# Attention and gated mixing in one kernel: steps of eight heads instead of four, with the score banks arranged by block and parity

## The chip, the cores and the metric

The kernel runs on one core of a Trainium2 chip. The metric is the time on the device in microseconds (us) of one execution. The engines are named as the profile names them: PE (TensorE) multiplies and transposes and writes into PSUM, DVE (VectorE) and ACT (ScalarE) read PSUM and work on what stands in it, POOL (GpSimd) works on SBUF alone, SP issues the transfers. PSUM is eight banks of 128 partitions by 512 float32 values. Each engine carries out its own instructions in their order and waits on semaphores for the others.

## The reference

For each of 16 batches of 256 tokens by 128 features: a layer norm, causal attention with 16 heads of 64, a gated channel mix beside it, and the sum of both with the input.

```python
xn = _layernorm(x, axis=-1)
# attention, H = 16 heads, D = 64
qkv = jnp.einsum('bse,ehd->bshd', xn, qkv_w) + qkv_b
q, k, v = jnp.split(qkv, 3, axis=-1)
logits = jnp.einsum('bqhd,bkhd->bhqk', q, k) / sqrt(64)
logits = jnp.where(causal_mask, logits, large_negative)
attn = jnp.einsum('bhqk,bkhd->bqhd', jax.nn.softmax(logits, axis=-1), v)
attn_out = jnp.einsum('bqhd,hde->bqe', attn, out_w) + out_b
# channel mix
x_prev = jnp.concatenate([zeros, xn[:, :-1, :]], axis=1)
xr = mu_r * xn + (1.0 - mu_r) * x_prev
xk = mu_k * xn + (1.0 - mu_k) * x_prev
r = jax.nn.sigmoid(jnp.einsum('btc,dc->btd', xr, W_r))
k_act = jnp.square(jax.nn.relu(jnp.einsum('btc,dc->btd', xk, W_k)))
return x + attn_out + r * jnp.einsum('btc,dc->btd', k_act, W_v)
```

## The kernel before

The work runs in steps of four heads, so four steps make a batch and 64 the kernel. `c` counts steps, `s.t` is the step inside its batch (0 to 3). Batches 1 to 14 run in one hardware loop, `run`; the first batch with its lead-in and the last with its drain are written out. The order on each engine is written by hand: `step_work` of each engine is what it does in one step, and nothing else orders it.

Tokens are cut into two blocks of 128 queries. The first block of a head needs 128 columns of scores, the second 256 (`CAUSAL` = 384 columns of one bank for a head). A head's way is spread over steps:

- step s: PE writes its scores into `ps_head[k]` (L492; both halves of a pair of heads, each on 64 rows of the array). DVE takes them out with scale, mask and row maximum, one instruction for each block (L741). ACT takes the exponential and its sum, again one for each block (L664). DVE inverts the sums (L751), and DVE (heads 0 and 2, L758) or POOL (heads 1 and 3, L352) multiplies the probabilities.
- step s+1: PE transposes the probabilities back into the same bank `ps_head[k]` (L506), once the new scores have been read out of it. DVE (heads 0, 2, 3, L767) or ACT (head 1, L674) copies the 384 columns to SBUF.
- step s+2: PE multiplies them with the values into the bank `ps_attn` (L547, each head on 64 columns of the array).
- step s+3: ACT and DVE split that bank into a high and a low part (L680, L770), and PE adds its out-projection to `ps_out` (L424 of `split_product`), which collects all eight pairs of a batch.

Between these stand the jobs of the batch, which take turns in the last two banks, `ps_side[0]` and `ps_side[1]`: eight query-key projections (`qk`, six multiplications of 256 columns each), four value projections (`v`, three of 512 columns), the transpose of the next normed input (`xT`) and the two stages of the mix (`mix_rk`, `mix_v`). A table gives each step its jobs:

```python
JOBS = ((("qk", 2), ("qk", 3), ("v", 0), ("v", 1)),
        (("qk", 4), ("qk", 5), ("qk", 6), ("mix_rk",)),
        (("qk", 7), ("v", 2), ("v", 3), ("xT",)),
        (("qk", 0), ("qk", 1), ("mix_v",)))
```

Job i uses bank i % 2, and waits until its former user's result has been taken out by ACT (for `mix_v` by DVE). On PE a step is: scores, jobs 0 and 1, out-projection, job 2, four transposed heads, job 3, values of two steps ago. On DVE it is: heads 0 and 1 out of their banks, the split of `ps_attn` (for values that PE finished at the end of the step before), heads 2 and 3, then the work of the batch and the copies. So the eight banks are four for heads, one for values, one for the out-projection and two for jobs.

## Time and profile before

| | |
|---|---|
| median of 3 runs | 506.3 us (506.04 to 506.36) |
| profiled execution, its own time | 506.1 us |
| its span, first to last instruction | 504.3 us |
| PE busy | 498.5 us (99%), 4377 instructions |
| DVE busy | 433.0 us (86%) |
| ACT busy | 432.2 us (86%) |
| POOL busy | 227.5 us (45%) |
| exponentials (L664), 512 | 229.5 us, 453 ns each |
| scores out of the banks (L741), 512 | 156.9 us, 353 ns each |
| copies of transposes on DVE (L767), 191 | 97.0 us, 547 ns each |

The time of an execution is 1.8 us longer than its span. The matmuls are pipelined: the length that the profile gives for one overlaps the next, so its share of busy time is an upper bound, and the distance from one start to the next is what a matmul costs. The same holds in part for DVE and ACT, whose instructions overlap by some tens of nanoseconds. Some matmul records are missing from the page's counts. The granted clock of PE is 1.00 for the whole span, that is 2.4 GHz.

### The profile page before, as it was taken

The numbers are of one execution on the slowest core, as the hardware profiler recorded it, in microseconds if no ns is written. First come the engines' busy times: TensorE is split into PE (matmuls) and PEld (weight loads), VectorE is DVE, ScalarE is ACT, GpSimd is POOL, SyncE is SP. The second block draws the span as 40 slices with busy tenths as digits, with TensorE's granted clock in tenths as the row PEclk, the third lists the DMA queues.
The fourth block names the chain that finished last, engine by engine and source line by source line (L and its number), as shares of the span: only waits on it lengthen the run. The fifth ranks groups of instructions, "written<-read, shape, count | busy, mean of one in ns | idle before, by whom it ended". The sixth has DMA issues, their size and how long they took to land.

```text
span 504.3 us, 16411 instructions
## 1 busy us (share of the span) xinstructions
PE 498.5 (99%) x4377; PEld 429.4 (85%) x4377; DVE 433.0 (86%) x2266; ACT 432.2 (86%) x1542; POOL 227.5 (45%) x420
## 2 busy tenths in 40 slices
PE   8999999999999999999999999999999999999997
PEld 7878888888888888888888888888888888888886
DVE  5998898898888888898888988988888988988876
ACT  5898898898898988988988988988989889889884
POOL 5774435354453444425444353544524444254441
DMA  6000000101001010010100001010010100100000
GB/s 213 14 2 2 23 10 0 31 0 31 0 0 31 0 31 0 0 31 0 31 0 21 10 0 31 0 31 0 0 31 0 31 0 0 31 0 21 3 22 12
DMA packets 11599, 8.78 MB, mean 17 GB/s; under 512 B 1472, under 2 KB 11072, under 8 KB 11584
## 3 DMA queue, kind: packets, MB, share of 16 engines
q1 hardware_dynamic: 11008, 8.59, 5.6%
q8 instruction: 7, 0.11, 0.1%
q10 hardware_dynamic: 576, 0.01, 0.1%
q14 instruction: 8, 0.07, 0.0%
HBM read 6.50 MB, written 2.10 MB: 17 GB/s over the span
## 4 chain that ended last, share of the span: by engine, by line
PE 96%; DVE 2%; issue 1%; ACT 1%; DMA 0%; POOL 0%; DVEq 0%; ACTq 0%; POOLq 0%
PE ps_side L424 32%; PE ps_head L492 19%; PE ps_attn L547 18%; PE ps_head L506 17%; PE ps_out L424 9%; PE ps_side L441 1%; DMA x_in<-x 0%; PE ps_side L547 0%; ACT qk L640 0%; DVE scores L741 0%; DVE probsT L767 0%; DVE xn L827 0%; DVE probs L758 0%; PE ps_out L537 0%; ACT probs L664 0%
## 5 line engine op out<-in xcount | busy, mean ns | idle before, releaser
L664 ACT ACTIVATE probs<-scores,neg_top 128x128 f32<-128x128 f32 (+1 forms) x512 | 229.5, 453 | 60.5 <-DVE neg_top L741 60.5
L352 POOL TENSOR_TENSOR probs<-probs,inv_total 128x128 f32<-128x128 f32 (+1 forms) x256 | 124.3, 506 | 232.0 <-DVE inv_total L751 232.0
L741 DVE CUSTOM_DVE_ANT_0 scores<-ps_head,mask 128x128 f32<-128x128 f32 (+1 forms) x512 | 156.9, 353 | 33.0 <-issue 32.9
L640 ACT ACTIVATE qk<-ps_side,bias 128x256 f32<-128x256 f32 x256 | 104.6, 460 | 0.7 <-PE ps_side L424 0.7
L767 DVE COPY probsT<-ps_head 128x384 f32<-128x384 f32 x191 | 97.0, 547 | 7.4 <-PE ps_head L506 4.0
L492 PE MATMUL ps_head<-qk 64*128 64x256 f32 (+1 forms) x1024 | 101.1, 337 | 0.6 <-ACT probsT L674 0.3
L664 ACT ACTIVATION_READ_ACCUMULATOR probs<-scores,neg_top 128x1 f32 x512 | 100.0, 195 | 0.0
L492 PEld LDWEIGHTS ps_head<-qk 64*128 64x128 f32 x1024 | 83.3, 187 | 17.6 <-issue 10.8
L547 PE MATMUL ps_attn<-probsT,v 128*64 128x256 f32 x992 | 94.3, 332 | 0.1
L506 PE MATMUL ps_head<-ident,probs 128*128 128x128 f32 x768 | 94.3, 273 | 0.0
L506 PEld LDWEIGHTS ps_head<-ident,probs 128*128 128x128 f32 x768 | 86.6, 141 | 4.5 <-issue 0.2
L547 PEld LDWEIGHTS ps_attn<-probsT,v 128*64 128x64 f32 x992 | 61.4, 136 | 30.9 <-DVE probsT L767 5.7
L758 DVE TENSOR_SCALAR probs<-probs,inv_total 128x128 f32<-128x128 f32 (+1 forms) x256 | 77.0, 343 | 2.9
L424 PE MATMUL ps_side<-xnT_hi,wq_hi 128*128 128x256 f32 x128 | 42.6, 333 | 0.6 <-ACT qk L640 0.5
L741 DVE DVE_READ_ACCUMULATOR2_ANT neg_top<- 128x1 f32 x512 | 42.6, 83 | 0.0
L770 DVE TENSOR_TENSOR attnT_lo<-ps_attn,attnT_hi 128x512 fp32r<-128x512 f32 x62 | 42.5, 686 | 0.0
L751 DVE RECIPROCAL inv_total<-total 128x2 f32<-128x2 f32 x256 | 40.0, 156 | 0.2 <-ACT probs L664 0.2
L680 ACT CAST attnT_hi<-ps_attn 128x512 fp32r<-128x512 f32 x62 | 36.9, 595 | 1.3 <-PE ps_attn L547 1.1
L424 PE MATMUL ps_out<-attnT_hi,wo_hi 128*128 128x256 f32 x128 | 37.9, 296 | 0.0
L424 PE MATMUL ps_side<-xnT_lo,wk_hi 128*128 128x256 f32 x128 | 36.0, 281 | 0.0
L424 PE MATMUL ps_side<-xnT_lo,wq_hi 128*128 128x256 f32 x128 | 36.0, 281 | 0.0
L424 PE MATMUL ps_out<-attnT_hi,wo_lo 128*128 128x256 f32 x128 | 36.0, 281 | 0.0
(115 smaller groups left out, 861.1 us busy)
## 6 DMA issues: line engine op xcount, KB each, us to landing
x_in<-x SPq DMA_DIRECT2D x16, 128.0 KB, 2.1
x_res<-xT SPq DMA_DIRECT2D x16, 128.0 KB, 2.2
outT<-y SPq DMA_DIRECT2D x16, 128.0 KB, 1.8
wqkv<-qkv_w SPq DMA_DIRECT2D x4, 384.0 KB, 6.0
wo<-out_w SPq DMA_DIRECT2D x1, 512.0 KB, 8.6
mix_wr<-w_r SPq DMA_DIRECT2D x1, 64.0 KB, 7.0
mix_wk<-w_k SPq DMA_DIRECT2D x1, 64.0 KB, 6.4
mix_wv<-w_v SPq DMA_DIRECT2D x1, 64.0 KB, 6.1
```

The costliest lines, as they stand in the source:

```text
L352: last = pool.tensor_tensor(block_probs, block_probs, inv_total[:, k, b:b + 1].to_broadcast([P, width]), ALU.mult)
L424: mm = pe.matmul(out, weights[a], acts[b], start=first and n == 0, stop=last and n == len(parts) - 1)
L492: mm = pe.matmul(ps_head[2 * j + n][:, cols], qk[at, pair, b * P:(b + 1) * P], qk[at, pair, TOKENS:TOKENS + (b + 1) * P], start=True, stop ...
L506: mm = pe.transpose(ps_head[k][:, cols], probs[:, u.t % 2, k, cols], ident[:])
L547: mm = pe.matmul(out[at, queries], v[:, b, h * D:(h + 1) * D], probsT[:, u.t % 2, 2 * j + n, cols], start=(b == 0), stop=(b == QB - 1))
L640: last = act.activation(qk[:, p, cols], out[:, cols], ACT.Identity, bias=bias[:, n, p:p + 1])
L664: last = act.activation(probs[:, s.t % 2, k, cols], scores[:, k, cols], ACT.Exp, bias=neg_top[:, k, b:b + 1], scale=-1.0, accum_out=total[ ...
L741: last = dve.tensor_tensor_reduce(scores[:, k, cols], ps_head[k][:, cols], mask[:, cols], -D ** -0.5, HIGHEST, ALU.add, ALU.min, neg_top[: ...
L751: dve.reciprocal(inv_total[:, k, :], total[:, k, :]).then_inc(inv_done, 1)
L758: last = dve.tensor_scalar(block_probs, block_probs, inv_total[:, k, b:b + 1], None, ALU.mult)
L767: dve.tensor_copy(probsT[:, u.t % 2, k, :], ps_head[k][:, 0:CAUSAL]).then_inc(probsT_dve, 1)
L770: dve.tensor_tensor(attnT_lo[:, u.slot(), cols], out, attnT_hi[:, u.slot(), cols].bitcast(F32), ALU.subtract).then_inc(attnT_split, 1)
```

## The change

The steps have eight heads: two steps make a batch. A step now is `first_step_of_batch` or `second_step_of_batch` on each engine, and the table of jobs is gone; each job has its place and its bank in these functions.

- The six banks `ps_bank` hold the scores by block and parity: banks 0 to 3 the second blocks (256 columns) of two heads each, (0,2), (1,3), (4,6), (5,7); banks 4 and 5 the first blocks (128 columns) of four heads each. All 512 columns are used. PE writes all second blocks and then all first blocks.
- DVE takes the scores out in quads of four heads of one block (`QUADS`). One inversion serves a quad. Copies are of a whole bank, 512 columns: four a step on DVE, two on ACT, in place of six of 384 on DVE and two on ACT for the same eight heads.
- The values of the eight heads two steps ago no longer have a bank of their own. PE computes them straight behind the scores, two pairs into `ps_side[0]` and two into `ps_side[1]`, and the jobs follow in the same banks. Before its first job in each bank PE waits for the split of that bank on ACT and DVE (`attnT_split`).
- Nor has the out-projection a bank: each step's takes its turn in `ps_side[0]`, and the two halves of a batch are added on DVE (`half_out`, then `y`), one instruction more a batch.
- Four jobs that stood ahead of the first scores of a batch are now `qk` 0 to 3 (it was 0 and 1).

```diff
-STEPS = 4
+STEPS = 2
...
+SECOND, FIRST = 1, 0
+BANKS = tuple((SECOND, (k, k + 2)) for k in (0, 1, 4, 5)) + tuple((FIRST, (n, n + 2, n + 4, n + 6)) for n in (0, 1))
+DVE_BANKS = (0, 2, 3, 4)
+ACT_BANKS = (1, 5)
+QUADS = ((SECOND, 0), (SECOND, 4), (FIRST, 0), (FIRST, 4))
+QUAD = 4
...
             # PE
+            def score_work(s):
+                if s.batch():
+                    banks_free(s, (0, 1))
+                    score_blocks(s, SECOND, (0, 1))
+                    banks_free(s, (2, 3))
+                    score_blocks(s, SECOND, (2, 3))
+                    banks_free(s, (4, 5))
+                    score_blocks(s, FIRST, (0, 1))
+                    score_blocks(s, FIRST, (2, 3))
...
+            def values_ready(u):
+                for n in (DVE_BANKS[-1], ACT_BANKS[-1]):
+                    wait(pe, copied(n), u.copies(n))
+                wait(pe, v_ready, u.v(2 * u.t + 1))
+            def pv_half(u, i):
+                for j in (0, 1):
+                    mm = pv_pair(u, 2 * i + j, ps_side[i], j * TOKENS)
+                mm.then_inc(pv_done, 1)
...
+            def first_step_of_batch(s):
+                u = s.back(2)
+                score_work(s)
+                if u.batch():
+                    values_ready(u)
+                    pv_half(u, 0)
+                    pv_half(u, 1)
+                turn_bank(s, 0)
+                if u.batch():
+                    wait(pe, attnT_split, u.halves(0))
+                qk_work(s, 4, 0)
+                turn_bank(s, 1)
+                if u.batch():
+                    wait(pe, attnT_split, u.halves(1))
+                qk_work(s, 5, 1)
+                turn_bank(s, 2)
+                wait(pe, qk_ready, s.qk(4))
+                qk_work(s, 6, 0)
+                turn_bank(s, 3)
+                wait(pe, qk_ready, s.qk(5))
+                qk_work(s, 7, 1)
+                turn_bank(s, 4)
+                wait(pe, qk_ready, s.qk(6))
+                if u.batch():
+                    wait(pe, half_out_done, s.count(1, -1))
+                    out_work(u, ps_side[0])
+                turn_bank(s, 5)
+                wait(pe, qk_ready, s.qk(7))
+                v_work(s, 0, 1)
+                if u.batch():
+                    wait(pe, half_out_done, s.count(1, 0))
+                v_work(s, 1, 0)
...
+            def second_step_of_batch(s):
+                u = s.back(2)
+                score_work(s)
+                if u.batch():
+                    values_ready(u)
+                    wait(pe, v_ready, s.v(1))
+                    pv_half(u, 0)
+                    pv_half(u, 1)
+                turn_bank(s, 0)
+                if u.batch():
+                    wait(pe, attnT_split, u.halves(0))
+                else:
+                    wait(pe, v_ready, s.v(1))
+                v_work(s, 2, 0)
+                turn_bank(s, 1)
+                if u.batch():
+                    wait(pe, attnT_split, u.halves(1))
+                elif s.batch():
+                    pe.wait_ge(bo_done, 1)
+                v_work(s, 3, 1)
+                turn_bank(s, 2)
+                wait(pe, v_ready, s.v(2))
+                xT_work(s)
+                if s.number() == -1:
+                    products_of_zeros(WARM_UP[1])
+                wait(pe, v_ready, s.v(3))
+                mix_rk_work(s)
+                turn_bank(s, 3)
+                if s.batch(1):
+                    wait(pe, xnT_hi_done, s.count(1, 2))
+                if u.batch():
+                    out_work(u, ps_side[0])
+                if s.batch():
+                    wait(pe, relu_done, s.count(1, 1))
+                qk_work(s, 0, 1, ahead=1)
+                turn_bank(s, 4)
+                if u.batch():
+                    wait(pe, y_done, s.count(1, 0))
+                elif s.number() == -1:
+                    pe.wait_ge(xnT_done, 1)
+                qk_work(s, 1, 0, ahead=1)
+                turn_bank(s, 5)
+                if s.batch(1):
+                    wait(pe, qk_ready, s.qk(0, ahead=1))
+                mix_v_work(s)
+                if s.batch(1):
+                    wait(pe, qk_ready, s.qk(1, ahead=1))
+                    qk_work(s, 2, 0, ahead=1)
...
-                if s.batch():
-                    for j in range(PAIRS_PER):
-                        score_pair(s, j)
-                side_work(s, 0)
-                side_work(s, 1)
-                out_work(s)
-                v_bias_work(s, 0)
-                side_work(s, 2)
-                v_bias_work(s, 1)
-                for k in range(GROUP):
-                    turn_head(s, k)
-                side_work(s, 3)
-                if s.number() == -2:
-                    products_of_zeros(WARM_UP[1])
-                pv_work(s)
...
             # ACT
+            def first_step_of_batch(s):
+                exp_blocks(s, SECOND, range(0, 6))
+                attn_hi(s, 0)
+                exp_blocks(s, SECOND, (6,))
+                attn_hi(s, 1)
+                exp_blocks(s, SECOND, (7,))
+                qk_out(s, 4, 0)
+                copy_bank(s, 1)
+                exp_blocks(s, FIRST, (0,))
+                qk_out(s, 5, 1)
+                exp_blocks(s, FIRST, (1, 2))
+                qk_out(s, 6, 0)
+                exp_blocks(s, FIRST, (3,))
+                qk_out(s, 7, 1)
+                exp_blocks(s, FIRST, (4, 5))
+                copy_bank(s, 5)
+                exp_blocks(s, FIRST, (6,))
+                if s.number() != 0:
+                    v_out(s, 0, 1)
+                exp_blocks(s, FIRST, (7,))
+                if s.number() != 0:
+                    v_out(s, 1, 0)
...
+            def second_step_of_batch(s):
+                exp_blocks(s, SECOND, range(0, 6))
+                attn_hi(s, 0)
+                exp_blocks(s, SECOND, (6,))
+                attn_hi(s, 1)
+                exp_blocks(s, SECOND, (7,))
+                v_out(s, 2, 0)
+                copy_bank(s, 1)
+                exp_blocks(s, FIRST, (0,))
+                v_out(s, 3, 1)
+                xT_out(s)
+                mix_rk_out(s)
+                exp_blocks(s, FIRST, (1, 2, 3, 4))
+                qk_out(s, 0, 1, ahead=1)
+                exp_blocks(s, FIRST, (5,))
+                qk_out(s, 1, 0, ahead=1)
+                copy_bank(s, 5)
+                exp_blocks(s, FIRST, (6,))
+                qk_out(s, 2, 0, ahead=1)
+                qk_out(s, 3, 1, ahead=1)
+                exp_blocks(s, FIRST, (7,))
...
             # DVE
+            def top_quad(s, q):
+                if s.batch():
+                    b, first = QUADS[q]
+                    wait(dve, scores_done, s.quads(q if b == SECOND else len(QUADS) - 1))
+                    wait(dve, exp_done, s.back(1).quads(q))
+                    dve.memset(clear[:, q:q + 1], 0.0)
+                    for k in range(first, first + QUAD):
+                        bank, cols = place(k, b)
+                        dve.tensor_tensor_reduce(scores[:, k, BLOCK_COLS[b]], ps_bank[bank][:, cols],
+                                                 mask[:, BLOCK_COLS[b]], -D ** -0.5, HIGHEST, ALU.add, ALU.min,
+                                                 neg_top[:, b, k:k + 1]).then_inc(masked_done, 1)
...
+            def split_attn(s, i):
+                u = s.back(2)
+                if u.batch():
+                    wait(dve, attnT_hi_done, u.halves(i))
+                    attn_lo(ps_side[i][:], i, slice(0, 2 * TOKENS))
...
+            def half_output(s, out):
+                if s.batch(-1):
+                    wait(dve, out_done, s.back(2).outs())
                     wait(dve, residue_done, s.count(1, 0))
+                    dve.scalar_tensor_tensor(out=half_out[:], in0=out[:, 0:TOKENS], scalar=bo_all[:, 0:1],
+                                             in1=rest[:], op0=ALU.add, op1=ALU.add).then_inc(half_out_done, 1)
+            def whole_output(s, out):
+                if s.batch(-1):
+                    wait(dve, out_done, s.back(2).outs())
+                    wait(dve, half_out_done, s.count(1, 0))
                     wait(dve, y_free, s.count(16, 0))
-                    dve.scalar_tensor_tensor(out=y[:], in0=ps_out[:, 0:TOKENS], scalar=bo_all[:, 0:1],
-                                             in1=rest[:], op0=ALU.add, op1=ALU.add).then_inc(y_done, 1)
...
+            def scores_in(s):
+                top_quad(s, 0)
+                invert_quad(s.back(1), 3)
+                top_quad(s, 1)
+                norm_quad(s.back(1), 3)
+                top_quad(s, 2)
+                top_quad(s, 3)
+            def first_step_of_batch(s):
+                scores_in(s)
+                split_attn(s, 0)
+                split_attn(s, 1)
+                copy_bank(s, 0)
+                invert_quad(s, 0)
+                norm_quad(s, 0)
+                copy_bank(s, 2)
+                residue(s)
+                mixed_input(s)
+                invert_quad(s, 1)
+                norm_quad(s, 1)
+                copy_bank(s, 3)
+                statistics(s)
+                copy_bank(s, 4)
+                half_output(s, ps_side[0])
+                invert_quad(s, 2)
+                norm_quad(s, 2)
+                normalise(s)
...
+            def second_step_of_batch(s):
+                scores_in(s)
+                split_attn(s, 0)
+                split_attn(s, 1)
+                copy_bank(s, 0)
+                invert_quad(s, 0)
+                norm_quad(s, 0)
+                copy_bank(s, 2)
+                invert_quad(s, 1)
+                norm_quad(s, 1)
+                split_x(s)
+                copy_bank(s, 3)
+                whole_output(s, ps_side[0])
+                copy_bank(s, 4)
+                invert_quad(s, 2)
+                norm_quad(s, 2)
+                gate(s)
```

PE, inside the loop: before, the end of one step and the start of the next (L506 transposes of a head, L424 a value projection, L547 the values, L492 the scores; L265 is the loop's register work).

```order
L506 MATMUL ps_head<-ident,probs 128x128 x3
L265 REGISTER_ALU
L424 MATMUL ps_side<-wv_hi,xnT_hi 128x512
L424 MATMUL ps_side<-wv_lo,xnT_hi 128x512
L424 MATMUL ps_side<-wv_hi,xnT_lo 128x512
L547 MATMUL ps_attn<-probsT,v 64x256 x2
L547 MATMUL ps_attn<-probsT,v 64x128 x2
L547 MATMUL ps_attn<-probsT,v 64x256 x2
L547 MATMUL ps_attn<-probsT,v 64x128 x2
L265 REGISTER_ALU
L492 MATMUL ps_head<-qk 128x256 x2
L492 MATMUL ps_head<-qk 128x128 x2
```

PE, inside the loop: now, the values behind the scores of a batch's second step (L495 the values, L486 the transposes of a bank, L437 value projections into the same two banks as the values; L257 register work). Ahead of these rows stand 16 matmul instructions of scores and half of the values.

```order
L495 MATMUL ps_side<-probsT,v 64x256 x2
L495 MATMUL ps_side<-probsT,v 64x128 x2
L495 MATMUL ps_side<-probsT,v 64x256 x2
L495 MATMUL ps_side<-probsT,v 64x128 x2
L257 REGISTER_ALU
L486 MATMUL ps_bank<-ident,probs 128x128 x4
L437 MATMUL ps_side<-wv_hi,xnT_hi 128x512
L437 MATMUL ps_side<-wv_lo,xnT_hi 128x512
L437 MATMUL ps_side<-wv_hi,xnT_lo 128x512
L257 REGISTER_ALU
L486 MATMUL ps_bank<-ident,probs 128x128 x4
L437 MATMUL ps_side<-wv_hi,xnT_hi 128x512
```

The values moved from the end of a step, behind all jobs, to its start, ahead of all jobs, and into the banks that the jobs use.

DVE, inside the loop: before, around the split of the values (L770), with heads taken out of their banks (L741) on either side.

```order
L741 ISA scores,neg_top<-ps_head,mask 128x128
L741 ISA neg_top 128x1
L741 ISA scores,neg_top<-ps_head,mask 128x256
L741 ISA neg_top 128x1
L265 ISA
L770 TENSOR_TENSOR attnT_lo<-ps_attn,attnT_hi 128x512
L265 REGISTER_ALU x2
L739 MEMSET clear 128x1
L741 ISA scores,neg_top<-ps_head,mask 128x128
L741 ISA neg_top 128x1
L741 ISA scores,neg_top<-ps_head,mask 128x256
L741 ISA neg_top 128x1
```

DVE: now, the last quads of the scores (L860), the splits (L890) and the first copy of a bank (L887).

```order
L860 ISA neg_top 128x1
L860 ISA scores,neg_top<-ps_bank,mask 128x128
L860 ISA neg_top 128x1
L860 ISA scores,neg_top<-ps_bank,mask 128x128
L860 ISA neg_top 128x1
L257 ISA
L890 TENSOR_TENSOR attnT_lo<-ps_side,attnT_hi 128x512
L257 REGISTER_ALU
L890 TENSOR_TENSOR attnT_lo<-ps_side,attnT_hi 128x512
L257 ISA
L887 COPY probsT<-ps_bank 128x2x256
L870 RECIPROCAL inv_total<-total 128x4
```

The split stood behind two heads of four and now stands behind all eight, sixteen instructions that take scores out.

## Rows read from the trace of the kernel before

**Rows 1.** The page, part 4: the chain that ended last, by engine.

```profile
PE 96%; DVE 2%; issue 1%; ACT 1%; DMA 0%; POOL 0%; DVEq 0%; ACTq 0%; POOLq 0%
```

**Rows 2.** Busy time by engine, one batch; the columns are in its first row.

```profile
core 0: us, PE busy (x) PEld busy (x) DVE busy (x) ACT busy (x) POOL busy (x), PEclk, DMA share, GB/s
190.24:220.86 30.62, 30.62 (x274) 26.38 (x272) 26.65 (x142) 26.82 (x98) 13.55 (x24) 1.00 0.05 13
```

**Rows 3.** Timeline of PE, batch 6: start, length, engine, line, op, tiles, count.

```profile
202.85 1.47 PE L506 MATMUL ps_head<-ident,probs 128*128 128x128 f32 x12
204.08 0.36 PE L424 MATMUL ps_side<-x_mix_hi,mix_w_hi 128*128 128x256 f32 x1
204.28 0.28 PE L424 MATMUL ps_side<-x_mix_lo,mix_w_hi 128*128 128x256 f32 x1
...
204.75 0.28 PE L424 MATMUL ps_side<-x_mix_hi,mix_w_lo 128*128 128x256 f32 x1
204.96 1.52 PE L547 MATMUL ps_attn<-probsT,v 128*64 128x256 f32 x16
206.41 1.58 PE L492 MATMUL ps_head<-qk 64*128 64x256 f32 x16
207.92 0.38 PE L424 MATMUL ps_side<-xnT_hi,wq_hi 128*128 128x256 f32 x1
208.14 0.28 PE L424 MATMUL ps_side<-xnT_lo,wq_hi 128*128 128x256 f32 x1
208.26 0.28 PE L424 MATMUL ps_side<-xnT_hi,wq_lo 128*128 128x256 f32 x1
```

**Rows 4.** Timeline of DVE in the step that starts at 206.41.

```profile
207.39 0.28 DVE L741 CUSTOM_DVE_ANT_0 scores<-ps_head,mask 128x128 f32<-128x128 f32 x1 [1.20 <-issue]
...
207.60 0.42 DVE L741 CUSTOM_DVE_ANT_0 scores<-ps_head,mask 128x256 f32<-128x256 f32 x1
...
207.95 0.16 DVE L751 RECIPROCAL inv_total<-total 128x2 f32<-128x2 f32 x1
208.03 0.29 DVE L741 CUSTOM_DVE_ANT_0 scores<-ps_head,mask 128x128 f32<-128x128 f32 x1
...
208.59 0.69 DVE L770 TENSOR_TENSOR attnT_lo<-ps_attn,attnT_hi 128x512 fp32r<-128x512 f32 x1
...
210.51 0.55 DVE L758 TENSOR_SCALAR probs<-probs,inv_total 128x128 f32<-128x128 f32 x2
210.98 0.16 DVE L751 RECIPROCAL inv_total<-total 128x2 f32<-128x2 f32 x1
```

**Rows 5.** Timeline of two engines, where PE waits for the split of the values.

```profile
223.20 0.69 DVE L770 TENSOR_TENSOR attnT_lo<-ps_attn,attnT_hi 128x512 fp32r<-128x512 f32 x1
...
223.94 0.39 PE L424 MATMUL ps_out<-attnT_hi,wo_hi 128*128 128x256 f32 x1
224.16 0.28 PE L424 MATMUL ps_out<-attnT_lo,wo_hi 128*128 128x256 f32 x1
```

**Rows 6.** Timeline of ACT in the step that starts at 206.41.

```profile
208.96 0.82 ACT L640 ACTIVATE qk<-ps_side,bias 128x256 f32<-128x256 f32 x2
209.68 0.40 ACT L664 ACTIVATE probs<-scores,neg_top 128x128 f32<-128x128 f32 x1
...
210.06 0.50 ACT L664 ACTIVATE probs<-scores,neg_top 128x256 f32<-128x256 f32 x1
...
210.56 0.57 ACT L646 COPY v<-ps_side 128x512 f32<-128x512 f32 x1
```

**Rows 7.** Timeline of POOL, the low part of the mixed input.

```profile
229.00 1.40 POOL L381 TENSOR_TENSOR x_mix_lo<-x_mix,x_mix_hi 128x512 fp32r<-128x512 f32 x1
```

**Rows 8.** Timeline of PE: first scores, and those of batches 1 and 15.

```profile
9.16 1.65 PE L492 MATMUL ps_head<-qk 64*128 64x256 f32 x16 [0.29 <-ACT qk L640]
...
37.20 0.49 PE L492 MATMUL ps_head<-qk 64*128 64x256 f32 x2
...
465.77 0.49 PE L492 MATMUL ps_head<-qk 64*128 64x256 f32 x2
```

773 lines of the change are left out of this document (350 added, 423 removed).

## The prediction

> **What bounds the kernel now.** I read the page's chain first. PE carries 96% of it, and nothing else more than 2% [rows 1]. Then the windows of one batch in mid-run: PE is busy for all of its 30.62 us, DVE for 26.65, ACT for 26.82, POOL for 13.55 [rows 2]. The fourteen batches from the second to the fifteenth take (465.77 - 37.20)/14 = 30.61 us each [rows 8], so one batch stands for all. The next question was whether PE works or only looks busy. The timeline of PE answers by the starts: matmuls of 256 columns follow each other by 0.12 us, with no hole between the kinds of work except about 0.1 us where the kind changes [rows 3]. So PE is bound by its own work. DVE and ACT have 4.0 and 3.8 us a batch to spare, which is not much, and a wait of PE for either goes straight into the time.
>
> **What PE gains.** The multiplications and transposes are the same in number. What falls is the number of changes between scores (64 rows of the array), values (64 columns) and full-array work. From a 256-column job to the values 0.21 us pass instead of 0.12, so 0.09 extra. Four heads' scores take 1.51 us to the next job, and that job's second matmul comes 0.22 behind its first instead of 0.12. With about 0.1 inside the 1.51 I put 0.2 on leaving the scores, and 0.1 on going from values to scores [rows 3]. That is 0.4 to 0.5 us a step, once in each of four steps before and of two now: 0.9 us a batch less. Jobs now alternate with transposes six times a step, which costs nothing: 12 transposes take 1.23 us up to the job and its second matmul is 0.08 late, 1.31 in all, or 0.109 each, and the return to transposes shows no gap [rows 3]. Without any wait a batch would be 30.6 - 0.9 - 0.1 (the wait in [rows 5], below) = 29.6 us.
> The Trainium skill says the same of these gaps (TensorEngine Tiling (Array Packing), Key Properties): a change of tiling mode, not of tile alone, drains the engine. The trace agrees with about 0.1 us a change; followed alone, the rule makes the changed kernel faster, which is the second rival below.
>
> **What the change adds: a wait of PE for DVE in each step.** T is the start of a step's scores.
> - DVE can start on the scores 0.98 us behind them now (206.41 to 207.39) [rows 3, 4]. The signal now comes after the second blocks of four heads instead of both blocks of two, by my estimate 0.2 later: T + 1.2.
> - Taking out a second block costs 0.35 us, a first block 0.21 (207.60 to 207.95, 207.39 to 207.60). Eight of each: 4.5. An inversion 0.08. The normalisation of two first blocks: a first and a second block take 0.47 (210.51 to 210.98), so 0.4 for two first ones. The split itself 0.69 [rows 4]. Sum: T + 6.85, and PE starts 0.05 after a split ends (223.20 + 0.69 = 223.89 to 223.94) [rows 5]: T + 6.9.
> - PE gets there sooner. Scores of eight heads are 2 x 1.3 us, values 2 x 1.3, four transposes 0.44, changes 0.5: T + 6.15. It waits 0.75 us, and everything else on PE is queued behind the waiting job. DVE's split stood behind two heads before, for values finished a step earlier; now it stands behind eight heads whose scores PE has only just written, so DVE cannot be ahead. This is a loop: scores, DVE, split, the rest of PE's step, next scores.
> - The rest of the first step: four qk jobs 4 x 6 x 0.118 = 2.83, five banks of transposes 2.18, out-projection 12 x 0.118 = 1.42, two value jobs 6 x 0.24 = 1.4 (512 columns at twice the pitch of 256, an estimate): 7.85. After a wait the second matmul comes 0.22 instead of 0.12 behind (223.94, 224.16) [rows 5]: 0.1 more. Step one is at least 14.85.
> - The second step's rest: two value jobs 1.4, input transpose 0.22, mix 0.71 and 0.35, out-projection 1.42, four qk 2.83, five banks 2.18: 9.1. DVE comes to its scores a little late, because the step before ends with the normed input, which waits for POOL's square root, queued behind the split of the mixed input (1.40 us for its low part) [rows 7]. The bounds of that lateness are 0 and about 1; I take 0.25. Step two is at least 6.9 + 0.25 + 9.1 + 0.1 = 16.35.
>
> So the loop alone gives 31.2 us a batch, more than now, though PE has 0.9 less to do.
>
> **Waits for ACT.** The banks of jobs are now also those of values and out-projections, and each job waits for ACT to empty the bank. ACT takes 0.72 us for a qk result, 0.38 for the exponential of a first block, 0.50 for a second [rows 6], and about 0.47 for a bank of 512 columns (estimate, from the 0.57 length of the copy of v less the overlap). Following it from the end of the first qk job (T + 7.75): result out at 8.5, bank copy 8.95, exponential 9.35, result 10.05, two exponentials 10.8, result out at 11.65 with its tail. PE wants that bank for the out-projection at T + 11.6. So this is a tie, 0 to 0.3 us, and 0.1 for the restart. Likewise I find 0.2 before the second value job, 0.35 before the mix in step two (the copy of the fourth v stands behind a bank copy and an exponential) and 0.25 before the third qk of the next batch. Each is uncertain by itself: together 0 to 3 us, and I take 1.0, the sum of those found. A batch is then 32.2 us.
> The Trainium skill (Perfetto Trace Analysis, Optimizing Scalar/DVE Operations) says that larger operations help an engine that is saturated, and that one which is not, but causes bubbles elsewhere, wants its instructions broken up. By [rows 2] neither DVE nor ACT is full, so the rule speaks against this change, as the wait above does. The fewer copies and inversions make DVE's day shorter by about 1 us a batch, but none of them stands before the split, so the loop does not get shorter.
>
> **Start, end and sum.** First scores: 9.16 us [rows 8] and two more qk jobs ahead of the last of them, 10.6. Batch 0 took 28.0 (37.20 - 9.16); it now has no values and no out-projection in it, but ACT has eight heads' exponentials (8 x 0.88) and four results (2.9) in its first step before PE can go on: 13.4 and 13.6, 27. Fourteen batches at 32.2: 450.8. From the start of batch 15 it takes 504.3 - 465.77 = 38.5 now [rows 8]. Then: first step 15.2; second step without the next batch's jobs, 17.0 - 3.0 = 14; and behind it values 2.8, transposes 2.6, out-projection 1.4, values 2.8, splits and out-projection 2, output 0.4, transfer 2, in all 14: 43.3. The pipeline drains eight heads at a time, and less of that lies beside other work. Sum 10.6 + 27 + 450.8 + 43.3 = 531.7, and 1.8 around the span: 533 us, against 506.1 of the profiled execution, which is 0.2 under the median of 506.3. That is 5% slower.
>
> **Rivals.**
> 1. The loop holds, but ACT is never late. A batch is 31.2, the end 1 shorter: 10.6 + 27 + 436.8 + 42.3 + 1.8 = 518 us. For it: each ACT wait is near a tie. Against: there are four or five of them, in an order that gives ACT fixed places.
> 2. The other side, faster: the drains of the array fall by half and the wait for the split isn't there, because PE takes as long to the first job as DVE does. A batch is 29.6, the end 2.8 shorter: 10.6 + 27 + 414.4 + 40.5 + 1.8 = 494 us. It decides from the point where DVE's 6.9 us of scores and split fit into PE's 6.15, so it needs 0.75 us that I have put wrongly: scores taken out faster in a row of equals, or PE slower through sixteen matmuls in a row. Equal with now needs a batch of about 30.3. Against it are the starts in [rows 4], which leave no air between them.
> 3. ACT binds: its queue is in order, a late result delays exponentials, these delay transposes. A batch of 34: 10.6 + 27 + 476 + 43.3 + 1.8 = 559 us. For it: 26.8 busy of 30.6 and bigger bursts [rows 2]. Against: it would still have 7 us idle a batch.
>
> **How the numbers follow.** Forecast 0.57, rival 1 0.20, rival 2 0.14, rival 3 0.09. The predicted time is 533. The range of 504 to 550 reaches through rival 1 towards rival 2, and part of the way to rival 3. Without rival 2 it would be 516 to 550. A measurement of this kernel can tell a change of about 0.2% (1 us) from none. Faster 0.14, with all of rival 2; within 0.2% is a narrow place between rivals 1 and 2, 0.03; slower 0.83.
>
> **What would show it.** In the changed profile: idle time before the first job behind the values (`qk` and `v` into `ps_side`), released by DVE `attnT_lo`, 0.6 to 1 us in each of about 30 steps; starts of the scores alternating by about 15.2 and 17.0 us; PE's share falling to about 93 to 95%; smaller waits released by ACT's results. The prediction is wrong if the first job follows the transposes without a gap, or if scores come every 14.8 us on average, as rival 2 has it. The step from PE's 6.15 to DVE's 6.9 is the one that I would doubt first.

## The result, and the profile after

| | before | after |
|---|---|---|
| median | 506.2 us (506.0 to 506.4, 4 runs) | 559.3 us (557.7 to 559.6, 4 runs) |
| ratio | | 1.104 (95% interval 1.102 to 1.107) |
| span of the profiled execution | 504.3 us | 557.5 us |
| first scores | 9.2 | 11.6 |
| batch 0, start of scores to start of scores | 28.0 | 33.8 |
| each of the fourteen batches behind it | 30.6 | 33.4 (the first 33.8) |
| from the scores of batch 15 to the end | 38.5 | 44.1 |

The change costs 10%; the forecast was 5% (533 us), and the time lies outside the range of 504 to 550. The page of the changed kernel (its first lines, two of its slices by engine, the chain):

```profile
span 557.5 us, 16038 instructions
...
PE 509.3 (91%) x4377; PEld 433.3 (78%) x4377; DVE 471.3 (85%) x1964; ACT 447.8 (80%) x1542; POOL 232.7 (42%) x420
...
PE   8789998999999899998999999899998999999988
...
PEclk9789999999999999999999999999999999999999
...
DVE 37%; PE 25%; issue 19%; POOL 9%; ACT 9%; DVEq 1%; ACTq 0%; POOLq 0%
```

DVE leads the chain where PE had 96% of it [rows 1]. The windows of batch 6, its first step, its second step and both, with the columns of [rows 2]:

```profile
212.83:229.10 16.27, 14.84 (x131) 12.43 (x131) 14.48 (x63) 13.98 (x50) 6.98 (x12) 1.00 0.00 0
229.10:246.24 17.14, 16.10 (x143) 13.88 (x142) 14.58 (x59) 13.84 (x48) 6.91 (x14) 1.00 0.08 23
212.83:246.24 33.41, 30.94 (x273) 26.31 (x272) 29.06 (x122) 27.82 (x97) 13.89 (x24) 1.00 0.04 12
```

The third number of a row is PE's busy time, the fifth DVE's. PE has 2.5 us a batch with nothing to do. DVE does 20 instructions fewer than before and is busy for 29.06 us instead of 26.65: not the shorter day that the prediction gave it. Where PE waits, from its timeline (start, length, line, and in brackets the idle time ahead with what ended it):

```profile
212.83 2.89 PE L447 MATMUL ps_bank<-qk 64*128 64x256 f32 x32
215.65 2.82 PE L495 MATMUL ps_side<-probsT,v 128*64 128x256 f32 x32
...
219.95 0.38 PE L437 MATMUL ps_side<-xnT_hi,wq_hi 128*128 128x256 f32 x1 [0.89 <-DVE attnT_lo L890]
...
225.12 0.36 PE L437 MATMUL ps_side<-attnT_hi,wo_hi 128*128 128x256 f32 x1 [0.25 <-ACT qk L746]
...
228.21 0.50 PE L437 MATMUL ps_side<-wv_hi,xnT_hi 128*128 128x512 f32 x1 [0.29 <-DVE half_out L952]
...
235.99 0.51 PE L437 MATMUL ps_side<-wv_hi,xnT_hi 128*128 128x512 f32 x1 [0.66 <-DVE attnT_lo L890]
...
238.98 0.39 PE L437 MATMUL ps_side<-x_mix_hi,mix_w_hi 128*128 128x256 f32 x1 [0.24 <-ACT v L755]
```

The loop that was forecast is there: with T = 212.83 the first job runs at T + 7.12 after a wait of 0.89 (forecast T + 6.9, wait 0.75), in the second step at T + 6.89 after 0.66. Two of the other signs were off: the steps take 16.27 and 17.14 us where I had named 15.2 and 17.0, so nearly all of the miss of a batch lies in its first step, and PE's share is 91%, not 93 to 95%. Had I stopped here, the loop would have been the explanation.

What had not been costed stands on DVE and POOL at the same moment. First the timeline of DVE, then that of POOL:

```profile
220.93 0.17 DVE L870 RECIPROCAL inv_total<-total 128x4 f32<-128x4 f32 x1
221.13 1.43 DVE L878 TENSOR_SCALAR probs<-probs,inv_total 128x256 f32<-128x256 f32 x2
222.55 0.69 DVE L887 COPY probsT<-ps_bank 128x512 f32<-128x512 f32 x1
```

```profile
221.18 1.24 POOL L353 TENSOR_TENSOR probs<-probs,inv_total 128x256 f32<-128x256 f32 x2 [4.04 <-DVE inv_total L870]
```

One inversion of four heads releases both engines together, and DVE's two normalisations take 1.43 us. The groups by shape put it in one number, first for the kernel before, then for the kernel after. The columns are busy us, mean ns of one, idle us ahead:

```profile
L758 DVE TENSOR_SCALAR probs<-probs,inv_total 128x256 f32<-128x256 f32 x128 | 45.4, 355 | 0.0
```

```profile
L878 DVE TENSOR_SCALAR probs<-probs,inv_total 128x256 f32<-128x256 f32 x128 | 91.4, 753 | 2.3
L887 DVE COPY probsT<-ps_bank 128x512 f32<-128x512 f32 x128 | 86.7, 680 | 11.1 <-PE ps_bank L486 11.1
```

The same normalisation of 256 columns took 355 ns and takes 753. The second line, DVE's copies of a bank out of PSUM, is used at the end.

### The profile page after: what moved, and what is told of

Read it like the earlier page. It is cut to its first block, busy times and chain, and to the rows that moved or that the text cites. A ratio compares the mean times of both kernels' runs of the same rounds, so it can differ in the third digit from the quotient of the medians.

```text
span 557.5 us, 16038 instructions
## 1 busy us (share of the span) xinstructions
PE 509.3 (91%) x4377; PEld 433.3 (78%) x4377; DVE 471.3 (85%) x1964; ACT 447.8 (80%) x1542; POOL 232.7 (42%) x420
## 4 chain that ended last, share of the span: by engine, by line
DVE 37%; PE 25%; issue 19%; POOL 9%; ACT 9%; DVEq 1%; ACTq 0%; POOLq 0%
DVE scores L860 17%; PE ps_side L437 17%; DVE probs L878 5%; DVE attnT_lo L890 4%; ACT qk L746 4%; ACT probs L722 3%; POOL probs L353 3%; PE ps_bank L447 3%; DVE neg_top L860 3%; POOL x_mix_hi L369 3%; DVE x_mix L909 2%; DVE probsT L887 2%; POOL rstd L379 2%; PE ps_bank L486 2%; ACT v L755 1%
## 5 line engine op out<-in xcount | busy, mean ns | idle before, releaser
L353 POOL TENSOR_TENSOR probs<-probs,inv_total 128x256 f32<-128x256 f32 (+1 forms) x256 | 127.5, 519 | 299.8 <-DVE inv_total L870 299.8
L860 DVE CUSTOM_DVE_ANT_0 scores<-ps_bank,mask 128x128 f32<-128x128 f32 (+1 forms) x512 | 149.6, 353 | 10.7 <-issue 10.7
L878 DVE TENSOR_SCALAR probs<-probs,inv_total 128x256 f32<-128x256 f32 (+1 forms) x256 | 129.8, 547 | 3.4
L486 PE MATMUL ps_bank<-ident,probs 128*128 128x128 f32 x768 | 116.1, 275 | 0.1
L486 PEld LDWEIGHTS ps_bank<-ident,probs 128*128 128x128 f32 x768 | 88.3, 140 | 10.2 <-DVE neg_top L860 4.8
L887 DVE COPY probsT<-ps_bank 128x512 f32<-128x512 f32 x128 | 86.7, 680 | 11.1 <-PE ps_bank L486 11.1
L447 PE MATMUL ps_bank<-qk 64*128 64x128 f32 (+1 forms) x1024 | 94.9, 336 | 0.0
L447 PEld LDWEIGHTS ps_bank<-qk 64*128 64x128 f32 x1024 | 82.5, 191 | 13.8 <-issue 5.5
L495 PE MATMUL ps_side<-probsT,v 128*64 128x256 f32 x1000 | 88.3, 329 | 0.3 <-issue 0.3
L495 PEld LDWEIGHTS ps_side<-probsT,v 128*64 128x64 f32 x1000 | 62.8, 137 | 22.0 <-issue 0.4
L437 PE MATMUL ps_side<-xnT_hi,wq_hi 128*128 128x256 f32 x128 | 44.9, 351 | 21.3 <-DVE attnT_lo L890 13.5
L437 PEld LDWEIGHTS ps_side<-xnT_hi,wq_hi 128*128 128x128 f32 x128 | 24.1, 188 | 29.6 <-issue 19.0
L437 PE MATMUL ps_side<-wv_hi,xnT_hi 128*128 128x512 f32 x64 | 31.6, 494 | 15.0 <-DVE attnT_lo L890 9.9
L860 DVE DVE_READ_ACCUMULATOR2_ANT neg_top<- 128x1 f32 x512 | 42.3, 83 | 0.0
L890 DVE TENSOR_TENSOR attnT_lo<-ps_side,attnT_hi 128x512 fp32r<-128x512 f32 (+1 forms) x63 | 40.3, 679 | 1.7 <-ACT attnT_hi L740 1.0
L437 PE MATMUL ps_side<-attnT_hi,wo_hi 128*128 128x256 f32 x124 | 37.5, 302 | 3.6 <-ACT qk L746 3.6
## 6 DMA issues: line engine op xcount, KB each, us to landing
wo<-out_w SPq DMA_DIRECT2D x1, 512.0 KB, 8.6
```

The lines of the kernel that those rows point to most:

```text
L353: last = pool.tensor_tensor(block_probs, block_probs, inv_total[:, b, k:k + 1].to_broadcast([P, width]), ALU.mult)
L437: mm = pe.matmul(out, weights[a], acts[b], start=first and n == 0, stop=last and n == len(parts) - 1)
L447: mm = pe.matmul(ps_bank[bank][:, cols], qk[at, pair, b * P:(b + 1) * P], qk[at, pair, TOKENS:TOKENS + (b + 1) * P], start=True, stop=True)
L486: mm = pe.transpose(ps_bank[n][:, cols.start + m * P:cols.start + (m + 1) * P], probs[:, u.t, k, b * P + m * P:b * P + (m + 1) * P], ident[:])
L495: mm = pe.matmul(out[at, queries], v[:, b, h * D:(h + 1) * D], probsT[:, j, n, cols], start=(b == 0), stop=(b == QB - 1))
L860: dve.tensor_tensor_reduce(scores[:, k, BLOCK_COLS[b]], ps_bank[bank][:, cols], mask[:, BLOCK_COLS[b]], -D ** -0.5, HIGHEST, ALU.add, ALU.min,
```

## The experiments

Batches are given from one start of scores to the next in mid-run; the kernel after has 33.40. Each kernel is the kernel after with the edit named; before_form alone starts from the kernel before. "..." stands for lines left out.

### Which cause holds the batch

**split_early.** DVE's order in both steps of a batch (the removal stands in each):

```diff
                 top_quad(s, 2)
+                split_attn(s, 0)
                 top_quad(s, 3)
+                split_attn(s, 1)
...
                 scores_in(s)
-                split_attn(s, 0)
-                split_attn(s, 1)
```

> DVE splits the first two pairs of values behind the third quad of scores instead of behind the fourth, and the other two behind the fourth. Theory A (the loop scores, DVE, split, rest of PE's step sets the time): PE's wait before the first job falls from 0.89 us to about 0.1, a new one of about 0.2 appears before the second job, so 0.6 us less in each of some 30 steps: 18 us less, about 541 us. Rival B (DVE's and ACT's total load sets it, the wait before the first job is only where it shows): the wait moves to the later jobs, and the time stays within 5 us of 559.

Measured: 559.1 us (558.7 to 559.9), batch 33.50. The waits before the first jobs are gone, and nothing is won. PE waits elsewhere instead: 1.05 us for DVE's half output before the second value job, 0.64 for `xnT_lo` before the first job of the next batch. My theory of the loop as the one cause (theory A) fell here.

**half_out_early.**

```diff
-                copy_bank(s, 4)
                 half_output(s, ps_side[0])
+                copy_bank(s, 4)
```

> DVE adds the first half of the output ahead of the copy of bank 4 instead of behind it, 0.57 us earlier, in the first step of each batch. Theory A: PE's wait of 0.44 us before the batch's second value job goes, 14 to 15 times: 6 us less, 553 us. Rival B (DVE sets the time by its total): no change, since DVE does the same work.

Measured: 553.7 us (552.4 to 553.9), batch 33.00. This is theory A's number for this edit, 0.40 us a batch, although split_early had just shown that the loop's own wait holds nothing up. PE's wait before the second value job went, and the one before the first job of the second step grew from 0.66 to 0.78 us. Rival B, for which only DVE's total counts, missed: DVE's work is the same, and its order changed the time.

**pool_norm_off** leaves POOL's normalisation out but for one column of each head.

```diff
-                    for k in (first + 1, first + 3):
-                        block_probs = probs[:, s.t, k, cols]
...
+                    for k in (first + 1, first + 3):
+                        one = probs[:, s.t, k, b * P:b * P + 1]
...
```

> POOL leaves the normalisation of the odd heads out, except for one column of each, so the output is not the reference's; its signals stay. Everything else is as in the changed kernel. Theory C (DVE's own normalisations, 0.68 us from start to start for a second block where 0.26 was the least before, are long because POOL works on SBUF at the same moment): they fall to 0.26, DVE saves about 3.4 us a batch, of which what stands before the first half of the output, the normed input and the next split counts: 0.5 to 1.5 us a batch, 10 to 20 us in all, about 545. If the longer time is the instruction's own, they stay at 0.68 and the time stays within 3 us of 559.

Measured: 548.4 us (546.7 to 550.5), batch 32.87. Not an instruction of DVE was touched. It is busy for 25.65 us a batch instead of 29.06, and its group of 256-wide normalisations more than halved:

```profile
L875 DVE TENSOR_SCALAR probs<-probs,inv_total 128x256 f32<-128x256 f32 x128 | 41.0, 359 | 2.3
```

**three_edits** has all of these, and **two_edits** the last two without the split, so both leave out what pool_norm_off leaves out.

> All three earlier edits together: VectorE splits the first outputs between its last two quads of scores, the half output goes ahead of VectorE's fourth bank copy, and GpSimd normalises one column of its heads only (left out of the computation). Theory C (two bounds take turns: VectorE's work, swollen by the contention with GpSimd, and the loop scores, split, first job; removing either alone shows little because the other holds): the loop's cut, which gave 0 alone, now gives its 0.9 + 0.66 us a batch on top of 0.53 and 0.40. Batch 33.4 - 1.5 - 0.5 - 0.4 = 31.0 or a little more, 520 to 528 us. Rival D (VectorE's sum of work alone sets the pace and the loop is never a bound): gains add as they were measured, 0 + 0.40 + 0.53, batch 32.5, about 542 us.

> Half output early and GpSimd normalising one column of its heads (left out of the computation), without the split between quads: what the loop scores, split, first job is worth once VectorE has room. Theory C: the gains of the two add, batch 32.47, 541 to 543 us, so that the split's share of the 31.27 is 1.2 us a batch where it was 0 alone. Rival I (the two edits overlap or unlock each other and the split still gives nothing): 523 to 527 us.

Measured: three_edits 522.8 us (522.5 to 526.2), batch 31.27; two_edits 546.7 us (546.4 to 549.9), batch 32.87. So the split, worth nothing in the kernel after, is worth 1.60 us a batch once DVE has room, just the 1.6 forecast for the loop (31.2 against 29.6). two_edits itself missed its expectation: the early half output, worth 0.40 alone, is worth nothing beside the other edit. Two bounds lie close together. The one is the loop, with a batch of 32.87. The other is DVE's work in its order, 33.40. Each hides what the other costs. With both relieved 31.27 is left, which is still 0.66 over the kernel before.

### Is it contention, and of what

**dve_norms** gives the second-block heads of POOL to DVE (the diff has POOL's part first); **dve_norms_order** has the edits of split_early and half_out_early beside that.

```diff
+                    if b == SECOND:
+                        return
...
-                    for k in (first, first + 2):
+                    for k in (first, first + 2) if b == FIRST else range(first, first + QUAD):
```

> The whole computation, but VectorE normalises all four heads of a second-block quad (256 columns wide) and GpSimd only heads of the first block (128 wide). If the lengthening of VectorE's 256-wide normalisations from 0.28 to 0.68 us is contention with GpSimd's at the same moment, each of them falls back to 0.28 even with twice as many, four take 1.12 us where two took 1.35, and a batch is 0.4 to 0.6 us shorter: 549 to 553 us. If they were slow for another reason (waiting on ScalarE's writes, say), four take 2.7 us, VectorE's day is 5 us a batch longer, and the kernel takes over 600 us.

> The whole computation: VectorE normalises all second-block heads, splits the first outputs between its last two quads of scores, and forms the half output ahead of its fourth bank copy. Theory C: with contention gone by a legal route, the order edits pay their 1.5 + 0.4 us a batch: batch 31.3 to 31.8, 528 to 536 us. Rival D: 0 + 0.4 on top of what the norms alone give, about 545 us.

Measured: 588.5 us (587.2 to 590.2) and 567.7 us (566.6 to 568.2). Both expectations missed, but neither rival fits: the timelines of DVE, and then of POOL, in dve_norms show both behaviours in one step.

```profile
231.00 1.14 DVE L887 TENSOR_SCALAR probs<-probs,inv_total 128x256 f32<-128x256 f32 x4
...
234.36 3.12 DVE L887 TENSOR_SCALAR probs<-probs,inv_total 128x256 f32<-128x256 f32 x4
```

```profile
234.40 1.04 POOL L374 TENSOR_TENSOR x_mix_hi<-x_mix,ones 128x512 fp32r<-128x512 f32 x1 [7.40 <-DVE inv_total L879]
235.52 1.28 POOL L377 TENSOR_TENSOR x_mix_lo<-x_mix,x_mix_hi 128x512 fp32r<-128x512 f32 x1
```

Four take 1.14 us with POOL idle and 3.12 beside POOL's split of the mixed input, which shares no data with them. PE then waits 1.97 us for the half output. What slows DVE is thus POOL's activity and not the probabilities.

**other_form** and **before_form** change only the form of DVE's normalisation (in before_form, of the 128-wide ones in the kernel before).

```diff
-                        last = dve.tensor_scalar(block_probs, block_probs, inv_total[:, b, k:k + 1], None, ALU.mult)
+                        last = dve.tensor_tensor(block_probs, block_probs,
+                                                 inv_total[:, b, k:k + 1].to_broadcast([P, (b + 1) * P]), ALU.mult)
```

> The whole computation, only the form of VectorE's normalisation changes: tensor_tensor with the inverse sum broadcast, in the place of tensor_scalar. In the trace of after only VectorE's tensor_scalar lengthens beside GpSimd work (753 ns; 348 ns in the kernel whose GpSimd was idle then), while its copies (681 and 677 ns), its scores (419 and 419) and its operations that read a matmul bank do not. Theory G (it is this form that loses to GpSimd's access): the 256-wide normalisation takes 0.41 us with a pitch of 0.34, VectorE's work falls by 0.68 us at each of four places a batch, and the time comes close to the run without GpSimd's normalisations, 549 to 552 us. Rival H (any VectorE work between two SBUF buffers loses as much): it stays at 0.7 us or more and the time at 559 or above.

> The kernel before, with tensor_tensor for VectorE's 128-wide normalisations. In its trace 28 of these lie beside GpSimd work and take 0.635 us where others take 0.286. If VectorE is not what the kernel before waits for (TensorE's waits there are small), the form changes nothing: 505.5 to 507 us. If VectorE's lengthening holds TensorE there too, 2 to 5 us less.

Measured: other_form 556.7 us (555.0 to 557.9), batch 33.32; before_form 511.8 us (511.7 to 512.0), ratio 1.011 (1.009 to 1.013). Both missed. DVE and then POOL in other_form:

```profile
217.45 1.18 DVE L878 TENSOR_TENSOR probs<-probs,inv_total 128x256 f32<-128x256 f32 x2
```

```profile
217.49 1.60 POOL L353 TENSOR_TENSOR probs<-probs,inv_total 128x256 f32<-128x256 f32 x2 [4.05 <-DVE inv_total L870]
```

With two inputs in SBUF both engines lose: DVE's pair takes 1.18 where theory G wanted 0.75, POOL's 1.60 where it took 1.24. Theory G was half right at best. As for before_form, the kernel before pays too. In its own trace a pair of one 128-wide and one 256-wide normalisation (the view merges them) takes 0.90 us beside `x_mix_hi`, while such a pair takes 0.55 elsewhere [rows 4]. DVE, then POOL:

```profile
228.37 0.90 DVE L758 TENSOR_SCALAR probs<-probs,inv_total 128x128 f32<-128x128 f32 x2
```

```profile
227.89 1.04 POOL L378 TENSOR_TENSOR x_mix_hi<-x_mix,ones 128x512 fp32r<-128x512 f32 x1
```

The new form shifted that moment, and in before_form the 256-wide one of that pair, still a `tensor_scalar`, starts with `x_mix_lo` and takes 1.43 us instead of 0.35:

```profile
231.37 1.43 DVE L762 TENSOR_SCALAR probs<-probs,inv_total 128x256 f32<-128x256 f32 x1
```

```profile
231.38 1.27 POOL L381 TENSOR_TENSOR x_mix_lo<-x_mix,x_mix_hi 128x512 fp32r<-128x512 f32 x1
```

A batch went from 30.6 to 30.97. There was less room on DVE than its 4 us of idle time suggested.

**form_and_order** has this form, the split between quads, the early half output and the early bias products (below).

> The whole computation: the form above, the split between the last two quads of scores, the half output ahead of the fourth bank copy, and the bias products in TensorE's first wait. By theories C, E and G together: batch 31.3 to 31.5 and the first batch 26 to 28 us, 520 to 524 us, still over the kernel before, since with no wait left for VectorE the batch of the three edits was 31.27 and that of before 30.6. By H: 545 or more.

Measured: 542.9 us (541.7 to 543.6), batch 32.63, between the two expectations. The form removes only part of the loss: DVE is busy for 28.50 us a batch, against 29.06 in the kernel after and 25.70 in three_edits.

### Does keeping the two engines apart close the gap

All four kernels here do the whole computation. They have DVE's normalisations from dve_norms, the early half output, the early bias products and, but for no_overlap_loop, the split between quads. They differ in what DVE does while POOL splits the mixed input. The first hunk, against the kernel after, is in all four:

```diff
+                invert_quad(s, 1)      # DVE, first step
+                norm_quad(s, 1)
+                statistics(s)
                 mixed_input(s)
-                invert_quad(s, 1)
-                norm_quad(s, 1)
                 copy_bank(s, 3)
-                statistics(s)
...
# POOL in no_overlap
+                    pool.tensor_tensor(rstd[:], ...)
                     pool.tensor_tensor(x_mix_hi[:], ...)
                     pool.tensor_tensor(x_mix_lo[:], ...)
-                    pool.tensor_tensor(rstd[:], ...)
                 norm_quad(s, 2)
# POOL in last_overlap, against no_overlap
+                norm_quad(s, 2)
                     pool.tensor_tensor(x_mix_hi[:], ...)
                     pool.tensor_tensor(x_mix_lo[:], ...)
-                norm_quad(s, 2)
# POOL in kept_apart, against last_overlap
+                        wait(pool, xn_done, s.count(1, 2))
                     pool.tensor_tensor(x_mix_hi[:], ...)
```

> The whole computation. VectorE normalises all second-block heads, GpSimd's split of the mixed input is moved behind the inverse deviations so that it runs beside VectorE's bank copies and not beside a normalisation, the half output goes ahead of the last copy, the first outputs are split between the last two quads of scores, and the bias products stand in TensorE's first wait. Theory C: VectorE's eight 256-wide normalisations of a step take 2.3 us in all (0.28 each), no instruction of TensorE waits over 0.5 us, and a batch is 31.3 to 31.8 us: 522 to 530 us. Rival D (VectorE's day or its order sets the step even so): over 540 us.

> The same, with both splits behind all four quads of scores again. Theory C: the loop of scores, split and first job comes back with its 1.6 us a batch, as between the three edits and the two edits (32.87 against 31.27): 546 to 554 us, and TensorE shows its waits of 0.7 to 0.9 us before the first job of each step. Rival D: no difference, as the split alone made none in the kernel after.

> The whole computation, as no_overlap, but GpSimd splits the mixed input behind its normalisation of the third quad, so that this split lies beside VectorE's scores of the next step, which read a matmul bank. Theory C: the third quad's two normalisations take 0.5 to 0.9 us and not 1.63, the next step's first scores start earlier by as much, and a batch is 31.3 to 31.6 us: 521 to 527 us. Rival D (something else than contention holds VectorE, so that the batch keeps its 32.30): 536 to 537 us.

> The whole computation, as last_overlap, with GpSimd's split of the mixed input waiting until VectorE has normalised the input, so that it lies beside scores only. Theory C: the batch follows VectorE's work of the first step: from no_overlap's 32.30 the third quad gives back 0.75 us and the input's normalisation 0.1, so 31.3 to 31.6, 521 to 527 us. Rival D: the batch stays at 32.3 or more, over 535 us.

| | us (range) | batch | DVE busy in it | difference |
|---|---|---|---|---|
| last_overlap | 552.5 (551.2 to 553.1) | 33.29 | 29.70 | 3.59 |
| no_overlap | 536.8 (536.0 to 538.2) | 32.30 | 28.72 | 3.58 |
| kept_apart | 529.6 (527.9 to 530.0) | 31.73 | 28.12 | 3.61 |
| no_overlap_loop | 553.8 (553.1 to 554.8) | 33.40 | 28.95 | |

Three expectations missed: no_overlap lies between its two, last_overlap went the other way, and kept_apart came 0.13 us a batch above its range. no_overlap_loop lies in its range, but the loop costs 1.10 us a batch here (33.40 against 32.30), not the 1.6 expected. The timelines of the first two say why. In no_overlap the overlap had moved to the third quad, in last_overlap to the input's normalisation, DVE first and POOL second:

```profile
220.98 0.88 DVE L889 TENSOR_SCALAR probs<-probs,inv_total 128x128 f32<-128x128 f32 x2
221.79 2.42 DVE L942 TENSOR_SCALAR xn<-x_in,mean_var,rstd 128x128 f32<-128x128 f32 x2
```

```profile
221.03 0.76 POOL L358 TENSOR_TENSOR probs<-probs,inv_total 128x128 f32<-128x128 f32 x2 [1.21 <-DVE inv_total L881]
221.74 1.04 POOL L381 TENSOR_TENSOR x_mix_hi<-x_mix,ones 128x512 fp32r<-128x512 f32 x1
222.86 1.27 POOL L384 TENSOR_TENSOR x_mix_lo<-x_mix,x_mix_hi 128x512 fp32r<-128x512 f32 x1
```

Two operations of 0.3 us end when POOL's two do. The same lines and the batch's window in kept_apart, where POOL waits for them (DVE's timeline, then the window):

```profile
214.77 0.89 DVE L891 TENSOR_SCALAR probs<-probs,inv_total 128x128 f32<-128x128 f32 x2
215.57 0.59 DVE L944 TENSOR_SCALAR xn<-x_in,mean_var,rstd 128x128 f32<-128x128 f32 x2
```

```profile
199.83:231.56 31.73, 31.39 (x273) 26.33 (x272) 28.12 (x130) 27.85 (x97) 9.37 (x16) 1.00 0.04 12
```

In the first three kernels of the table, with the same work, the batch is DVE's busy time plus 3.6 us, to 0.03 us. These 3.6 us are the same waits in all three, 2.5 before the first scores of a batch and 0.7 before the second step's last copy above all, both for PE. Between these kernels a microsecond lost beside POOL is a microsecond of the kernel. kept_apart reaches 529.6, 0.5 us a batch short of three_edits, and PE has no idle time of more than 0.14 us ahead of a job in that window. It is 4.5% over the kernel before (1.043 to 1.047). No version here beats it.

### The first batch

**warm_fill** puts products of zeros where PE waits in batch 0 and between the bias products; **bias_early** moves the bias products into the first of these waits, and from `ps_side[1]` into `ps_bank[0]`, whose scores have been read out by then:

```diff
                 turn_bank(s, 2)
+                if s.number() == 0:
+                    v_bias_work()
                 wait(pe, qk_ready, s.qk(4))
...
-                if s.number() == 0:
-                    v_bias_work()
```

> In the first step of batch 0 PE multiplies zeros into a bank that DVE has emptied, 12 products where it waits for the first qk result, 6 before the first value job, and one before each product of the value bias. Theory D (the granted clock fell to half from about 19.6 to 33.3 us because PE had been idle before, and that cost 4 to 6 us): the clock stays at 1.00 through batch 0, the first scores of batch 1 come about 4 us sooner, the time is 555. Rival: batch 0 is set by ACT and DVE, the clock costs nothing, time 559 or more by the products themselves.

> Only the first batch changes: the sixteen one-column products of the bias stand where TensorE waits for ScalarE's first result of the step (2.1 us idle), into a spent score bank, and not behind the value jobs. Theory E (in batch 0 TensorE's stretch 21.97 to 33.5 at half clock is in series with everything: 3.55 us of bias products, 5.3 us of scores where 2.9 is usual): 3.5 us at least go, and if the clock stays at full another 2 to 4: 552 to 556 us, batch 0 between 26 and 30.3 us. Rival F (the other engines' wait on data or GpSimd's work set the length of batch 0): under 1 us, 558.5 or more.

Measured: warm_fill 560.2 us (558.4 to 560.9), batch 0 35.1, so theory D missed; bias_early 555.8 us (555.0 to 556.7), batch 0 30.0, as theory E had it. Why, from the timeline of PE in batch 0 of the kernel after, and its windows:

```profile
18.23 0.39 PE L437 MATMUL ps_side<-xnT_hi,wq_hi 128*128 128x256 f32 x1 [2.12 <-ACT qk L746]
...
21.97 0.76 PE L437 MATMUL ps_side<-wv_hi,xnT_hi 128*128 128x512 f32 x1 [1.18 <-ACT qk L746]
...
24.76 3.55 PE L585 MATMUL ps_side<-bias,wo 128*128 128x1 f32 x16
28.24 5.32 PE L447 MATMUL ps_bank<-qk 64*128 64x256 f32 x32
```

```profile
16.00:20.00 4.00, 1.76 (x11) 1.45 (x11) 3.93 (x24) 4.00 (x17) 1.32 (x3) 0.95 0.02 4
...
24.00:28.00 4.00, 4.00 (x19) 3.41 (x17) 1.31 (x3) 0.00 (x0) 0.00 (x0) 0.50 0.11 33
```

PE had waited for ACT's result and had 1.76 us of work in 4. Then the granted clock is 0.50, the lower of its two levels (1.2 of 2.4 GHz), until about 33 us. The scores take 5.32 us where a full clock has 2.89, and the sixteen bias products stand alone in series: DVE ends its last work before them at 25.6, and no other engine works from 26 to 28. Moving them took 3.9 us off batch 0. The windows of warm_fill, and then the bias products and one window of bias_early, show what the clock did there:

```profile
20.00:24.00 4.00, 3.49 (x23) 2.66 (x21) 3.30 (x14) 3.59 (x16) 2.83 (x6) 1.00 0.00 0
24.00:28.00 4.00, 3.07 (x25) 3.10 (x25) 1.38 (x3) 0.00 (x0) 0.10 (x1) 0.91 0.11 33
28.00:32.00 4.00, 4.00 (x21) 3.53 (x22) 0.33 (x3) 0.00 (x0) 0.00 (x0) 0.50 0.00 0
```

```profile
16.06 1.84 PE L585 MATMUL ps_bank<-bias,wo 128*128 128x1 f32 x16
```

```profile
20.00:24.00 4.00, 2.91 (x10) 2.26 (x10) 3.29 (x14) 3.54 (x16) 2.82 (x6) 0.50 0.00 0
```

The zeros kept the clock at 1.00 through the stretch from 20 to 24 us, where the kernel after has 0.50. It fell only at about 27 us, so the scores behind it still took 5.02 us, and the zeros between the bias products had lengthened PE's own work. In bias_early the sixteen products take 1.84 us at full clock, against 3.55 at the lower one, and the clock is at 0.50 from 20 to 24 us all the same. No run here has a full clock through the whole of batch 0, so what that would be worth stays open.

## Why the prediction was wrong

- **Mode changes, 0.9 us a batch: the mechanism held, and the size nearly.** Thirty-two scores take 2.89 us in one run where sixteen took 1.58 [rows 3], and the values 2.82 against twice 1.52: 2 x (3.16 - 2.89) + 2 x (3.04 - 2.82) = 1.0 us a batch by the lengths, which include modelled ends. Added up from one start to the next, scores and values take 11.83 us in a batch of the kernel before and 11.14 in the kernel after, which is 0.7. The kernel is slower all the same, because more came on top. Rival 2 needed DVE's scores and split to fit into PE's 6.15 us, and the wait of 0.89 us shows that they did not.
- **The loop scores, DVE, split, first job: the mechanism and its size held, its place did not.** Waits of 0.89 and 0.66 us against 0.75 and 1.0 worked out, and 1.60 a batch measured between two_edits and three_edits. But in the kernel after it is not what ends last: taking it away gave nothing. The first sign that I had named (waits of 0.6 to 1 us in about 30 steps) came in full and still did not show the cause of the time. Only a kernel without them could.
- **ACT's waits, 1.0 us: undersized, and not ACT's alone.** With loop and contention gone (three_edits), a batch is 31.27, where the terms 29.6 + 1.0 give 30.6. So 0.7 us is missing, 9 us over the fourteen batches, the largest single miss. Added up from start to start, transposes and jobs take 20.12 us a batch there against 18.78 in the kernel before: 1.34 more, where the prediction had 0.9 (1.0 of new waits less the old one of 0.1). The other 0.2 is the mode term. PE's idle times ahead of jobs are at most 0.14 us there, and how much of the 1.34 is waiting for ACT stays open.
- **The step that failed: DVE's day.** The prediction let DVE's work fall and kept DVE out of the sum but for the split. I took the normalisation of two heads from a pair of [rows 4] that lay beside idle time of POOL (0.55 us for two), and let DVE's work fall by 1 us a batch. It rose by 2.4 (29.06 against 26.65). With POOL's normalisations left out it is 25.65, just the 1 us less, so the count of instructions was right and their length beside POOL was not. Before, an inversion served one head and so one of the two engines; now it serves four heads and releases both at once. The longer day sets 33.40 in the place of 32.87, and with the 0.7 above that is the 1.2 us by which each batch missed 32.2, 17 us over the fourteen. The contention is 7 us of these, and 0.5 of the 2.8 us by which a batch grew: by size less than the 0.7 above, but the one mechanism that the prediction did not have.
- **A mean share read as room.** I judged DVE by its share of a batch. In the kernel after it waits 2.5 us before the first scores of a batch, and from its second instruction there to the end of that step it has no wait over 0.1 us. The rule that bears on its length is another than the one I weighed. The Trainium skill (SBUF — State Buffer, Who interferes with whom) says that DVE and GpSimd share one pair of ports, that a `tensor_scalar` in a mode that uses both pairs and a GpSimd instruction shut each other out, the first to issue having the pair to its end, that an operation with two SBUF inputs contends with GpSimd's reads, and that one with at most one SBUF input outside such a mode does not. The traces agree on which operations lose: four `tensor_scalar` take 1.14 us with POOL idle and 3.12 beside it; other_form's pair takes 1.18; copies of a bank have a median of 681 ns beside idle time of POOL and 677 ns beside its work. Who came first is not to be seen in the start times: in dve_norms DVE's first starts at 234.36, POOL's at 234.40, and it is DVE's that lasts 1.23 us.
- **Batch 0, 27 against 33.8: two terms put at nothing.** I saw that ACT would hold PE there, but put neither the sixteen bias products (0.12 us each before, 3.55 us in all now) nor the clock into the sum. The first step took 16.6 us for 13.4, the second 17.2 for 13.6, and 2.4 of the latter are scores at the lower clock. That is 7 us of the 26 missed.
- **First scores and end:** 11.6 against 10.6, 44.1 against 43.3. The sum of what was missed is 1.0 + 6.8 + 17 + 0.8 = 26 us, which is 533 to 559. Rival 3 has the number 559 by a batch of 34 with ACT as the bound. ACT's busy time in the window is 27.82 of 33.41 and no experiment found it leading, so that rival is not what happened, and its 559 is luck.
